# Attention's input norm by statistics instructions, with products issued between transposes

### What is the reference?

```python
def _layernorm(x, axis=-1, eps=1e-05):
    m = jnp.mean(x, axis=axis, keepdims=True)
    v = jnp.var(x, axis=axis, keepdims=True)
    return (x - m) / jnp.sqrt(v + eps)
...
    x = x + _L1_attn_ref(_layernorm(x, axis=-1), L1_attn_w_qkvw, L1_attn_w_out)
...
def _L1_attn_ref(x, w_qkvw, w_out):
    ...
    qkvw = x @ w_qkvw          # 4096 x 128 by 128 x 512
    ...                        # split in q, k, v, w; softmax attention; o * w @ w_out
```

### Which lines change?

The norm takes mean and variance from the statistics instructions of VectorE (`bn_stats`, `bn_aggr`), and ScalarE applies scale and shift, one activation for each tile. On TensorE, four products of the first half stand between the transposes of chunks 5, 6 and 7; ScalarE's evictions of these products stand between its norm and copy work of the chunks. Loops over chunks are written out. The eviction function now takes one product.

```diff
-            tot, negmean, var, rstd = (sb1(n, [P, CT]) for n in ("tot", "negmean", "var", "rstd"))
-            ss = sb1("ss", [P, 2, CT])
-            xc, sq = sb1("xc", [P, 2, CT, D]), sb1("sq", [P, CT, D])
+            stat, mv = sb1("stat", [P, TILES, 6]), sb1("mv", [P, TILES, 2])
+            var, rstd, shift = (sb1(n, [P, TILES]) for n in ("var", "rstd", "shift"))
             xn = sb1("xn", [P, 2, CT, D])
...
-                    with pe.Fori(0, CHUNKS // 2) as i:
-                        for u in range(2):
-                            pe.wait_ge(q.xn_ready, 2 * i + u + 1)
-                            pe.wait_ge(q.xt_copied, 2 * i + u + 1)
-                            for t in range(CT):
-                                last = nc.tensor.transpose(tp[:, u, t * P:(t + 1) * P], xn[:, u, t, :], k.ident[:, :])
-                            last.then_inc(q.t_psum, 1)
-                    pe.wait_ge(q.loaded, 32)
-                    pe.wait_ge(q.xt_copied, 2 + CHUNKS)
-                    for n in range(ALL):
+                    def transposes(c):
+                        pe.wait_ge(q.xn_ready, c + 1)
+                        if c >= 2:
+                            pe.wait_ge(q.xt_copied, c - 1)
+                        for t in range(CT):
+                            last = nc.tensor.transpose(tp[:, c % 2, t * P:(t + 1) * P], xn[:, c % 2, t, :], k.ident[:, :])
+                        last.then_inc(q.t_psum, 1)
+
+                    def project(n):
                         half, h = divmod(n, AH)
+                        if h == 0:
+                            pe.wait_ge(q.xt_copied, HALF_CHUNKS * (half + 1))
                         if n >= 4:
-
                             pe.wait_ge(q.p_dve if n % 2 else q.p_act, (n - 4) // 2 + 1)
                         nc.tensor.matmul(pp[:, n % 4, :], by_h[:, h, half * P:(half + 1) * P], wq[:, :], start=True, stop=True).then_inc(q.p_psum, 1)
 
-                def copy_out(engine, copy, done, own):
-                    for n in range(own, ALL, 2):
-                        half, h = divmod(n, AH)
-                        engine.wait_ge(q.p_psum, n + 1)
-                        dst = qkvw[:, half::2, :, h]
-                        copy(dst, pp[:, n % 4, :].rearrange("p (i c) -> p i c", c=GW)).then_inc(done, 1)
+                    for c in range(HALF_CHUNKS + 1):
+                        transposes(c)
+                    pe.wait_ge(q.loaded, 32)
+                    for n in range(ALL):
+                        project(n)
+                        if n % 4 == 3 and HALF_CHUNKS + 1 + n // 4 < CHUNKS:
+                            transposes(HALF_CHUNKS + 1 + n // 4)
...
-                    nc.scalar.sem_inc(q.xt_copied, 2)
-
-                    def squares(c, u):
-
-                        act.wait_ge(q.xc_ready, c + 1)
-                        for t in range(CT):
-                            last = nc.scalar.activation(sq[:, t, :], xc[:, u, t, :], ACT.Square, accum_out=ss[:, u, t:t + 1])
-                        last.then_inc(q.sq_ready, 1)
-
-                    def copy_xt(c, u):
+                    def normalised(c):
+                        act.wait_ge(q.shift_ready, c + 1)
+                        if c >= 2:
+                            act.wait_ge(q.t_psum, c - 1)
+                        for i in range(CT):
+                            n = CT * c + i
+                            last = nc.scalar.activation(xn[:, c % 2, i, :], k.x[:, n, :], ACT.Identity, scale=rstd[:, n:n + 1],
+                                                        bias=shift[:, n:n + 1])
+                        last.then_inc(q.xn_ready, 1)
+
+                    def copy_xt(c):
                         act.wait_ge(q.t_psum, c + 1)
-                        cols = by_h[:, :, ds(c * BATCHES_C * AR, BATCHES_C * AR)].rearrange("p h (b r) -> p h b r", r=AR)
-                        nc.scalar.activation(cols, tp[:, u, :].rearrange("p (b h r) -> p h b r", h=AH, r=AR), ACT.Copy)\
+                        at = c * BATCHES_C * AR
+                        cols = by_h[:, :, at:at + BATCHES_C * AR].rearrange("p h (b r) -> p h b r", r=AR)
+                        nc.scalar.activation(cols, tp[:, c % 2, :].rearrange("p (b h r) -> p h b r", h=AH, r=AR), ACT.Copy)\
                             .then_inc(q.xt_copied, 1)
 
-                    squares(0, 0)
-                    with act.Fori(0, CHUNKS // 2 - 1) as i:
-                        for u in range(2):
-                            squares(2 * i + u + 1, 1 - u)
-                            copy_xt(2 * i + u, u)
-                    squares(CHUNKS - 1, 1)
-                    copy_xt(CHUNKS - 2, 0)
-                    copy_xt(CHUNKS - 1, 1)
-                    copy_out(act, lambda o, i: nc.scalar.activation(o, i, ACT.Copy), q.p_act, 0)
+                    def evict(n):
+                        copy_out(act, lambda o, i: nc.scalar.activation(o, i, ACT.Copy), q.p_act, n)
+
+                    normalised(0)
+                    for c in range(CHUNKS):
+                        if c + 1 < CHUNKS:
+                            normalised(c + 1)
+                        copy_xt(c)
+                        if c >= HALF_CHUNKS:
+                            evict(4 * (c - HALF_CHUNKS))
+                            evict(4 * (c - HALF_CHUNKS) + 2)
+                    for n in range(AH, ALL, 2):
+                        evict(n)
...
-                    def stats(c, u):
-                        ch = Chain(dve, q.stats, 2 * c)
-                        ch.link(nc.vector.tensor_reduce(tot[:, :], k.x[:, ds(CT * c, CT), :], AX.X, ALU.add))
-                        ch.link(nc.vector.tensor_scalar(negmean[:, :], tot[:, :], -1.0 / D, None, ALU.mult))
-                        nc.vector.tensor_tensor(xc[:, u, :, :], k.x[:, ds(CT * c, CT), :],
-                                                negmean[:, :].unsqueeze(2).broadcast_to(over), ALU.add).then_inc(q.xc_ready, 1)
-
-                    def finish(c, u):
-                        dve.wait_ge(q.sq_ready, c + 1)
-                        nc.vector.tensor_scalar(var[:, :], ss[:, u, :], 1.0 / D, LN_EPS, ALU.mult, ALU.add).then_inc(q.var_ready, 1)
-
-                    def normalised(c, u):
+                    def moments(c):
+                        ch = Chain(dve, q.stats, (CT + 1) * c)
+                        for i in range(CT * c, CT * c + CT):
+                            ch.mark(nc.vector.bn_stats(stat[:, i, :], k.x[:, i, :]))
+                        for n, i in enumerate(range(CT * c, CT * c + CT)):
+                            dve.wait_ge(q.stats, ch.base + n + 1)
+                            last = nc.vector.bn_aggr(mv[:, i, :], stat[:, i, :])
+                        ch.link(last)
+                        nc.vector.tensor_scalar(var[:, tiles(c)], mv[:, tiles(c), 1], LN_EPS, None, ALU.add).then_inc(q.var_ready, 1)
+
+                    def shifted(c):
                         dve.wait_ge(q.rstd_ready, c + 1)
-                        dve.wait_ge(q.xt_copied, c + 1)
-                        nc.vector.tensor_tensor(xn[:, u, :, :], xc[:, u, :, :], rstd[:, :].unsqueeze(2).broadcast_to(over), ALU.mult)\
-                            .then_inc(q.xn_ready, 1)
-
-                    stats(0, 0)
-                    with dve.Fori(0, CHUNKS // 2 - 1) as i:
-                        for u in range(2):
-                            c = 2 * i + u
-                            finish(c, u)
-                            stats(c + 1, 1 - u)
-                            normalised(c, u)
-                    for c in (CHUNKS - 2, CHUNKS - 1):
-                        finish(c, c % 2)
-                        if c == CHUNKS - 2:
-                            stats(c + 1, 1)
-                        normalised(c, c % 2)
-                    copy_out(dve, lambda o, i: nc.vector.tensor_copy(o, i), q.p_dve, 1)
+                        nc.vector.scalar_tensor_tensor(shift[:, tiles(c)], mv[:, tiles(c), 0], -1.0, rstd[:, tiles(c)], ALU.mult, ALU.mult)\
+                            .then_inc(q.shift_ready, 1)
+
+                    moments(0)
+                    for c in range(CHUNKS):
+                        if c + 1 < CHUNKS:
+                            moments(c + 1)
+                        shifted(c)
+                    for n in range(1, ALL, 2):
+                        copy_out(dve, lambda o, i: nc.vector.tensor_copy(o, i), q.p_dve, n)
...
-                    with pool.Fori(0, CHUNKS // 2) as i:
-                        for u in range(2):
-                            pool.wait_ge(q.var_ready, 2 * i + u + 1)
-                            nc.gpsimd.tensor_tensor(rstd[:, :], var[:, :], neghalf[:, :], ALU.pow).then_inc(q.rstd_ready, 1)
+                    for c in range(CHUNKS):
+                        pool.wait_ge(q.var_ready, c + 1)
+                        nc.gpsimd.tensor_tensor(rstd[:, tiles(c)], var[:, tiles(c)], neghalf[:, :], ALU.pow).then_inc(q.rstd_ready, 1)
```

(17 more changed lines are left out.)

### Where does the old version spend its time?

One profiled execution on the slowest core, in us unless ns is written; L12 is line 12 of the kernel. 1 busy time (PEld: TensorE's weight loads), 2 busy tenths in 40 slices (PEclk: granted clock), 3 DMA queues, 4 the chain that ended last, 5 costly groups with the idle time before them and its releaser, 6 DMA issues. The chain is left out here.

```text
span 1710.0 us, 21997 instructions
## 1 busy us (share of the span) xinstructions
PE 1163.5 (68%) x6670; PEld 938.9 (55%) x6670; DVE 1194.5 (70%) x2543; ACT 755.8 (44%) x1476; POOL 846.2 (49%) x766
## 2 busy tenths in 40 slices
PE   4629980478888788876459950267646999966674
PEld 4528860366666666665348840145532888853453
DVE  6737756577877778656538746598845999947893
ACT  4328866355464555524148845133344122212331
POOL 5735662332333433215726652166531898834673
PEclk9959995588788887875569985588958999987888
DMA  7756843000000000000258742000000001110001
GB/s 240 234 204 240 274 169 103 1 1 1 0 0 0 0 0 0 0 1 31 97 184 282 272 139 66 8 1 0 1 8 0 7 19 25 25 25 1 0 1 50
DMA packets 75422, 115.78 MB, mean 68 GB/s; under 512 B 28320, under 2 KB 55568, under 8 KB 68432
## 3 DMA queue, kind: packets, MB, share of 16 engines
q1 hardware_dynamic: 63536, 95.79, 17.5%
q0 software_dynamic: 9088, 18.89, 3.2%
q10 hardware_dynamic: 2720, 0.18, 0.1%
HBM read 77.90 MB, written 36.93 MB: 67 GB/s over the span
## 5 line engine op out<-in xcount | busy, mean ns | idle before, releaser
L895 POOL DMA_INDIRECT moe_z<-moe_arena x156 | 166.0, 1064 | 138.4 <-DVE moe_arena L870 99.4
L697 POOL DMA_INDIRECT moe_xg<-moe_arena,route_idx x128 | 125.9, 984 | 64.6 <-issue 36.0
L862 DVE TENSOR_TENSOR moe_rounded<-moe_arena,moe_rounded 128x512 fp32r<-128x512 f32 (+1 forms) x184 | 112.4, 611 | 58.9 <-ACT moe_arena L829 56.0
L1664 POOL TENSOR_TENSOR ssm_l_aul<-ssm_upto,ssm_l_al 128x1024 fp32r<-128x1024 f32 x32 | 89.3, 2808 | 96.8 <-DVE ssm_l_al L1542 96.8
L2226 POOL TENSOR_TENSOR attn_v<-attn_e,attn_qkvw 128x1024 f32<-128x1024 f32 x64 | 112.3, 1786 | 28.0 <-PE attn_sum L2254 14.8
L2254 PE MATMUL attn_sum<-attn_v,const_ident 128*128 128x256 f32 x512 | 115.2, 381 | 0.7 <-POOL attn_v L2226 0.2
L829 ACT ACTIVATE moe_arena<-moe_banks,moe_w 128x512 f32<-128x512 f32 (+1 forms) x184 | 114.7, 626 | 0.0
L1828 PE MATMUL fp_g_ps<-fp_wg,fp_xqt 128*128 128x352 f32 x128 | 68.8, 629 | 55.5 <-DVE fp_h L1955 43.8
L2254 PEld LDWEIGHTS attn_sum<-attn_v,const_ident 128*128 128x128 f32 x512 | 95.4, 190 | 15.8 <-POOL attn_v L2226 3.7
L828 ACT ACTIVATE moe_rounded<-moe_banks,moe_w 128x512 fp32r<-128x512 f32 (+1 forms) x138 | 86.5, 627 | 31.8 <-PE moe_banks L779 20.8
L1427 ACT ACTIVATE ssm_l_w<-ssm_l_d 128x512 f32<-128x512 f32 x96 | 57.5, 598 | 86.0 <-PE ssm_l_d L1296 61.8
(11 more groups left out here) (362 smaller groups left out, 3943.5 us busy)
## 6 DMA issues: line engine op xcount, KB each, us to landing
moe_w<-moe_wpack SPq DMA_DIRECT2D x46, 1032.0 KB, 5.3
moe_arena<-moe_xg SPq DMA_DIRECT2D x32, 264.0 KB, 4.8
moe_wpack<-moe_rounded SPq DMA_DIRECT2D x8, 1024.0 KB, 4.8
moe_arena<-moe_z SPq DMA_DIRECT2D x16, 512.0 KB, 3.9
moe_xg<-moe_arena SPq DMA_DIRECT2D x20, 264.0 KB, 6.3
moe_arena<-in_L_ffn_w_dram SPq DMA_DIRECT2D x16, 256.0 KB, 5.6
moe_z<-moe_arena POOLq DMA_INDIRECT x156
moe_xg<-moe_arena,route_idx POOLq DMA_INDIRECT x128
```

The costliest lines, as they stand in the source:

```text
L697: nc.gpsimd.indirect_dma_start(m.xg[:, :], bass.IndirectOffsetOnAxis(ap=idx[:, j, i:i + 1], axis=0), rows[:, j, i, :], None).then_inc(m.sc ...
L862: nc.vector.tensor_tensor(hl[:, i, cols], h[:, i, cols], hh[:, i, cols].bitcast(FP32), ALU.subtract).then_inc(m.hl_ready, 1)
L895: nc.gpsimd.indirect_dma_start(m.z[:, :], bass.IndirectOffsetOnAxis(ap=xb[:, b % XBUFS, i, D:D + 1].bitcast(INT32), axis=0), orow[:, b % O ...
L1664: nc.gpsimd.tensor_tensor(aul[:, t, :, :], m.upto[:, :].unsqueeze(1).broadcast_to([P, HEADS, P]), al[:, t, :].bitcast(FP32).unsqueeze(2).b ...
```

### How long did it take before?

| | |
|---|---|
| median of 3 runs | 1708.48 us (1706.83 to 1711.1) |
| profiled execution: its time, its span | 1711.76 us, 1710.0 us |
| granted TensorE clock, mean of the span | 0.808 |
| busy share of the span: TensorE matmul, weight load | 68%, 55% |
| VectorE, ScalarE, GpSimd | 70%, 44%, 49% |
| first VectorE instruction of the block that is changed | at 1253.10 us |
| the 64 matmul records of its products | 1281.58 us to 1312.16 us |

### Did it help?

The kernel now needs 0.83% less time.

The kernel takes 1694.35 us (median of 18 runs, 1683.45 to 1699.35); the kernel before took 1708.04 us (18 runs, 1695.1 to 1712.24). The ratio is 0.9917 with a 95% interval of 0.99 to 0.9935, so the change saves about 14 us of 1708 (11 to 17).

What follows compares the result with a forecast made beforehand. The block stands alone between two layers, its norm (28.5 us) and products (30.6 us) in series. Products starting 13.5 us earlier, partly kept, end near 1302 against 1313: 11 us saved, 1697.5 us, 8 in 10 between 1692 and 1704.

Steps and rivals of the forecast that it cites:

- The prediction's mechanism: In the changed block: ScalarE sets the norm's pace, products start after the fifth chunk's transposes, near 1268, 13.5 us earlier.
- The first transposes: Start of the block: transposes begin near 1258.3, about where they did, since statistics, power and scaling are in series.
- VectorE's statistics of a chunk: In the norm: 0.86 us plus short instructions on VectorE, about 1.8 us a chunk in all.
- ScalarE's pace: In the norm: scaling of 1.65 us and a copy of 0.60 us make 2.3 us a chunk.
- ScalarE's work for a group: Between groups of products: 1.65 + 0.60 + 2 x 1.03 = 4.3 us, nearly level with TensorE.
- The first four products: Start of the products on TensorE: some 6.8 us until the clock has risen.
- The second half of the products: End of the block: product 16 starts near 1287; sixteen products of 0.86 us and the last eviction end near 1302.
- The forecast's other side: Between product groups: transposes and waits keep TensorE at its lower clock, products end near 1319, kernel 1714 us; no separate chance.

### Why was the prediction right, and by how much its terms were off?

The main cause of the outcome, shown by the runs: after the change the first of the 32 products starts 12.95 us into the attention layer's input block (norm, transposes and products) instead of 28.48 us, and behind it TensorE has no gap, so the block falls from 60.42 to 45.54 us and the kernel from 1708.04 to 1694.35 us. The 15.53 us of the earlier start, less 1.29 us for three sets of transposes that now stand between products, plus 0.65 us by which the products lose less to TensorE's lower clock (2.29 us after, 2.94 us before, against products all at the higher clock), make up the 14.88 us of the block.

**Both parts are needed for it.** With the new norm alone, and all products behind all transposes as before, the block took 51.03 us (9.39 us less than before) and the kernel 1701.93 us, 9.1 us less than the kernel before on the same chip. With the new order alone, products between the last three sets of transposes but the norm of before, the block took 49.83 us (10.59 us less) and the kernel 1701.65 us, 9.4 us less. The two would add up to 19.98 us and give 14.88 us together. Of the 5.1 us that are lost, 3.1 us are in the start: the norm shortens each chunk from some 3.05 to 2.02 us, and the order takes three chunks out of the wait, so for those three the shorter time counts no more. The other 2 us lie in the stretch at the lower clock, which cost 0.85 and 1.76 us less than before with one part alone and 0.65 us less with both.

**The prediction's mechanism held.** It said that the norm's chain of four engines gives way to a pace set by ScalarE, that the products then start when the fifth chunk is transposed, and that the groups of four products issued between transposes keep TensorE and ScalarE about equally busy. The trace shows each of these: from one group to the next both engines take 3.87 us, TensorE for a set of transposes and four products, ScalarE for scaling, copy and two evictions. It forecast 1697.5 us against 1694.35 us measured, a saving of 11 us where it was 13.7 us between the medians and 14.9 us in the block. Three terms of the sum were sized too long, all in the same direction, so the forecast did not come right by large errors that cancel:

- The first transposes were put 5.2 us into the block and came 4.44 us into it; VectorE's statistics of a chunk cost 1.32 us, not "about 1.8 us".
- ScalarE's pace was taken as 2.3 us a chunk, by adding scaling and copy, 1.65 and 0.60 us; back to back they take 2.01 us, as each starts about 0.1 us before the end of the one ahead. Over four chunks this is about 1.1 us, and another half microsecond goes because no copy stands between the scalings of the first two chunks. Less some 0.4 us, as the forecast left the last transposes ahead of the products only half a microsecond where they took 0.91 us, and with the first term, this puts the first product 2 us earlier than forecast. Such overlaps make ScalarE's work for a group 3.87 us and not 4.3 us. The Trainium skill, page "ScalarE: Activation LUTs", section "What ACT_TABLE_LOAD costs", says that activations in a row overlap by about 93 ns, that one with a per-partition bias takes about 280 + 0.833 N ns, and that each per-partition operand adds about 93 ns. For 128 elements with a per-partition bias and scale that gives an estimate of 480 ns. The trace agrees: one takes 0.482 us here, four take 1.64 us, that is 0.1 us of overlap at each step.
- The first four products were given 6.8 us, all at the lower clock; they took 5.89 us, since the clock rose within the group. The second half of the products started some 30.3 us into the block (1276.72 us and four more products) and not 34 us, and its length, 15 us with the last eviction, was as forecast.

**The forecast's other side did not come.** It was that transposes and waits between the groups would keep TensorE at its lower clock (1.2 GHz; the higher is 2.4 GHz). In all six kernels that were run the clock rose within the first four products, after the work had become dense, and then stayed to the end of the products: all later groups of four took 3.60 us, and the granted clock, averaged over the products, was 0.91 before and 0.93 after. Even in the run in which TensorE stood idle 1.67 us ahead of two sets of transposes (the first product one chunk later, ScalarE's order unchanged), the group between them took 3.60 us. What the change depends on instead is that ScalarE's order fits TensorE's: in that run the two waits put the block at 49.61 us; with the evictions moved along it was 45.84 us.

What stays open is why the excess at the lower clock was 2.29 us in one kernel and 1.01 us in another: there is one profile of each, which cannot part the order of the work from chance. Two kernels, those with the first product one chunk later, do the same work up to that product, and both had 1.01 us; two are too few to decide it. The Trainium skill, page "TensorE: Matmul & The Clock Gate", section "Part 1: The HAM clock gate", says that the point of transition varies from run to run of the same kernel; no run here shows that, and it would allow chance as the reason.

### What carries over to other kernels?

When a stage must finish as a whole before another starts, and the engine of the second then runs without gaps, the length of both is the time to the first piece of the second plus a fixed run: look for how much of the first stage that piece really needs, here four of eight chunks. Gains that move the same start need not add: 9.4 us by a faster first stage and 10.6 us by needing less of it gave 14.9 us together. When two in-order engines feed each other, write both orders from one list, since moving one of them by a chunk without the other cost 3.8 us of the block here (49.61 against 45.84 us, one profile of each).

### What did the runs show of the hardware that was not expected?

- Activations in a row on ScalarE take less than the sum of their lengths: 1.64 us for four that take 0.482 us each, and 2.01 us for a scaling of four tiles (1.64 us) and a copy (0.58 us).
- How long TensorE stays at its lower clock (1.2 GHz; the higher is 2.4 GHz) when dense work begins differed between kernels with nearly the same work: the first four products took 5.89 us, 4.78 us and 4.61 us, where they take 3.60 us at the higher clock. The spread of 1.3 us hid most of the cost of starting a chunk later (45.84 against 45.54 us).
- The statistics of four tiles of 128 x 128 on VectorE, with mean, variance and shift, take 1.32 us; single instructions are 0.276 us (statistics) and 0.148 us (aggregation). VectorE was thus ahead of ScalarE's 2.01 us at every chunk after the first and did not set the pace.
